# Edge features copied to PSUM by ScalarE, and VectorE's one-hots ahead of its masks, in a graph network's message step

## The edit

ScalarE gets a new step: it copies the chunk's 96 columns of edge features from `attr_s` into free columns of the chunk's bank in `ps_g`, between the distances of `hot_b` and those of `onehot`. VectorE's product reads the features there in place of `attr_s`. The load of the next features into the slot waits for the copy. In VectorE's step, `hot_a_step` for two chunks ahead moves in front of `mask_step` and `picked_a_step` for the next chunk.

```diff
         G_IN, G_FEAT, G_X = slice(0, ZW), slice(ZW, ZW + CW), slice(ZW + CW, ZW + 2 * CW)
+        ATTR = slice(ZW + 2 * CW, ZW + 2 * CW + TILES * FEAT)
...
                     load_src(bass.ds(c + SLOTS, 1), j)
+                    sp.wait_ge(s_edge, c + 1 + done)
+                    sp.sem_inc(s_start, 1)
                     load_attr(bass.ds(c + SLOTS, 1), j)
...
+                def edge_step(r, j, first):
+
+                    c = r * SLOTS + j
+                    act.wait_ge(s_attr[j], loads(layer, r))
+                    if not first:
+                        act.wait_ge(s_add, c - SLOTS + 1 + done)
+                    elif layer == 0:
+                        act.wait_ge(s_turned, NBLOCKS)
+                    else:
+                        act.wait_ge(s_backed, layer * NBLOCKS)
+                    copy(ps_g[:, j, ATTR], attr_s[j][:].rearrange("p t f -> p (t f)")).then_inc(s_edge, 1)
...
                 def hots(r, j, first):
                     far_step(r, j, first)
+                    edge_step(r, j, first)
                     dist_step(r, j, first)
...
-                def product(j, tiles):
+                def product(j, tiles, of):
                     n = tiles.stop - tiles.start
                     return v.tensor_tensor(
                         zx[j][:, tiles, 0:FEAT, :],
-                        attr_s[j][:, tiles, :].unsqueeze(3).to_broadcast([P, n, FEAT, D]),
+                        of.unsqueeze(3).to_broadcast([P, n, FEAT, D]),
                         zx[j][:, tiles, FEAT, :].unsqueeze(2).to_broadcast([P, n, FEAT, D]), ALU.mult)
...
-                    dve.wait_ge(s_attr[j], loads(layer, r))
+                    dve.wait_ge(s_edge, c + 1 + done)
...
-                    product(j, slice(0, TILES)).then_inc(s_form, 1)
+                    product(j, slice(0, TILES), ps_g[:, j, ATTR].rearrange("p (t f) -> p t f", t=TILES)) \
+                        .then_inc(s_form, 1)
...
+                    if later := ahead(r, j, last, 2):
+                        hot_a_step(*later, first and j + 2 < SLOTS)
                     if then:
                         mask_step(*then, first and j + 1 < SLOTS)
                         picked_a_step(*then, first and j + 1 < SLOTS)
-                    if then := ahead(r, j, last, 2):
-                        hot_a_step(*then, first and j + 2 < SLOTS)
```

More of the change, by code:

```diff
@@ L164, in gnn @@
         G_IN, G_FEAT, G_X = slice(0, ZW), slice(ZW, ZW + CW), slice(ZW + CW, ZW + 2 * CW)
+        ATTR = slice(ZW + 2 * CW, ZW + 2 * CW + TILES * FEAT)
+        assert ATTR.stop <= 512
         ends_row = g_sum[:, 0:2 * RUNS].rearrange("p (m r) -> p m r", m=2)
@@ L186, in gnn @@
         s_red_a, s_red_b = sem("s_red_a"), sem("s_red_b")
-        s_form, s_dist, s_onehot = sem("s_form"), sem("s_dist"), sem("s_onehot")
+        s_form, s_dist, s_onehot, s_edge = sem("s_form"), sem("s_dist"), sem("s_onehot"), sem("s_edge")
         s_place, s_g, s_gcopy, s_agg, s_add = sem("s_place"), sem("s_g"), sem("s_gcopy"), sem("s_agg"), sem("s_add")
@@ L908, in run @@
                     taken(dve, w_rows, 1)
-                    product(0, slice(0, PER_G)).then_inc(w_form, 1)
+                    product(0, slice(0, PER_G), attr_s[0][:, 0:PER_G, :]).then_inc(w_form, 1)
                     base = nc.values_load(run_i[0:1, bass.ds(c * GROUPS + g, 1)], engines=(DVE,), min_val=0,
```

## The program it belongs to

```python
# x (12500, 16), src and dst (400000,), dst sorted, edge_attr (400000, 8), all f32 but the indices
h = maximum(layernorm(x), 0)
for i in range(3):
    W = (edge_attr @ ew[i] + eb[i]).reshape(E, 16, 16)
    msg = einsum('ei,eio->eo', h[src], W)
    h = segment_sum(msg, dst, num_segments=12500) + h @ rw[i] + rb[i]
    h = relu(batchnorm(h)) if i < 2 else relu(h)
return x + h @ pred_w + pred_b
```

## The kernel as it stood

| | |
|---|---|
| time, median of 3 | 8447.27 us (8434.86 to 8457.95) |
| profiled execution: time, span | 8441.88 us, 8440.1 us |
| TensorE busy | 7658.2 us (91%) |
| VectorE busy | 6567.5 us (78%) |
| GpSimd busy | 6347.6 us (75%) |
| ScalarE busy | 5230.9 us (62%) |
| 20 matmuls of the pair (L461, `hots_b`), a chunk | 2504.8 / 783 = 3.20 us |
| 30 matmuls of the triple (L461, `hots_a`), a chunk | 3658.4 / 783 = 4.67 us |
| ScalarE's copy of 144 columns from PSUM (L575) | 0.290 us |
| VectorE's reduction of the triple (L816) | 1.153 us |
| GpSimd's gathers (L378) | 5481, 1138 ns each, idle before them 1773.2 us, 1718.5 of it put down to issue |

### One profiled run, no edit

The page is one execution under the profiler, slowest core; times in us unless marked ns, Lnnn a source line. Parts: engine busy times, 40 slices in busy tenths (PEclk is TensorE's granted clock), DMA queues, the critical chain, the costliest instruction groups (busy, mean ns, idle before and its releaser), DMA issues. The chain is left out here.

```text
span 8440.1 us, 195136 instructions
## 1 busy us (share of the span) xinstructions
PE 7658.2 (91%) x61932; PEld 6731.5 (80%) x61932; DVE 6567.5 (78%) x11187; ACT 5230.9 (62%) x15772; POOL 6347.6 (75%) x5593
## 2 busy tenths in 40 slices
PE   6999999999899999999999999989999999999998
PEld 5988888888887588888888888848888888888884
DVE  7988878888787588888888888848788888888772
ACT  5766666666665566666666666646666666666662
POOL 5777777777776577777777777747777777777771
PEclk8999999999999799999999999969999999999996
DMA  2111111111111011111111111101111111111110
GB/s 55 31 29 27 28 28 28 27 28 28 28 27 25 18 28 28 28 28 28 28 28 27 28 28 28 25 16 28 28 28 28 27 28 28 28 28 28 27 28 12
DMA packets 617664, 232.33 MB, mean 28 GB/s; under 512 B 430737, under 2 KB 616308, under 8 KB 617360
## 3 DMA queue, kind: packets, MB, share of 16 engines
q1 hardware_dynamic: 442224, 186.48, 8.5%
q0 software_dynamic: 175392, 45.25, 7.6%
HBM read 225.27 MB, written 5.94 MB: 27 GB/s over the span
## 5 line engine op out<-in xcount | busy, mean ns | idle before, releaser
L378 POOL DMA_INDIRECT zxs<-h_table,src_s x5481 | 6238.4, 1138 | 1773.2 <-issue 1718.5
L461 PE MATMUL ps_p<-h_split,hots_a 125*128 125x320 f32 x23490 | 3658.4, 313 | 307.9 <-DVE hots_a L787 307.3
L461 PEld LDWEIGHTS ps_p<-h_split,hots_a 125*128 125x128 f32 x23490 | 3454.4, 188 | 515.9 <-issue 321.9
L596 ACT ACTIVATE hots_b<-code_s,rowpart_neg 125x256 fp32r<-125x256 f16 x3915 | 1649.7, 497 | 2227.8 <-PE ps_p L461 2192.5
L461 PE MATMUL ps_p<-h_split,hots_b 125*128 125x320 f32 x15660 | 2504.8, 314 | 0.0
L461 PEld LDWEIGHTS ps_p<-h_split,hots_b 125*128 125x128 f32 x15660 | 2298.3, 188 | 175.9 <-issue 164.4
L829 DVE TENSOR_TENSOR zxs<-attr_s,zxs 128x1536 f32<-128x1536 f32 x783 | 1383.0, 1766 | 1276.0 <-DMA zxs<-h_table,src_s 1271.0
L610 ACT ACTIVATE onehot<-iota,fact_s 128x32 f32<-128x32 f32 x9396 | 2067.2, 306 | 0.0
L802 DVE TENSOR_TENSOR picked<-ps_p,masks 128x960 f32<-128x960 f32 (+1 forms) x1566 | 1540.1, 983 | 66.9 <-DVE masks L796 22.4
L787 DVE TENSOR_SCALAR hots_a<-code_s,rowpart 125x384 fp32r<-125x384 f16 x3915 | 1358.5, 413 | 2.9 <-DMA code_s<-code_table 2.8
L490 PE MATMUL ps_g<-zxs,onehot 128*32 128x144 f32 x18792 | 740.3, 290 | 416.3 <-DVE zxs L829 253.7
(11 more groups left out here) (98 smaller groups left out, 1576.0 us busy)
## 6 DMA issues: line engine op xcount, KB each, us to landing
code_s<-code_table SPq DMA_DIRECT2D x783, 156.2 KB
zxs<-h_table,src_s POOLq DMA_INDIRECT x5481
attr_s<-in_edge_attr SPq DMA_DIRECT2D x783, 48.0 KB
src_s<-in_src SPq DMA_DIRECT2D x783, 6.0 KB
fact_s<-facts_table SPq DMA_DIRECT2D x783, 9.0 KB
facts_table<-g_sum SPq DMA_DIRECT2D x1, 2349.0 KB, 7.0
h_table<-h_rows SPq DMA_DIRECT2D x3, 781.2 KB
g_sum<-in_dst SPq DMA_DIRECT2D x1, 1566.0 KB, 23.8
```

The costliest lines, as they stand in the source:

```text
L378: pool.indirect_dma_start(out=to, out_offset=None, in_=h_table, in_offset=bass.IndirectOffsetOnAxis(ap=rows[:, t:t + 1], axis=0)).then_inc ...
L461: last = mm(ps_p[:, bank, 0:PART * D], hot[:, m, k * P:(k + 1) * P], h_split[:, h, m, :], start=(m == 0 and h == 0), stop=(m == PARTS - 1 ...
L596: last = nc.scalar.activation(hot_b[:, m, :], code_s[j][:, TRIPLE * P:], ACT.Abs, bias=rowpart_neg[0:ROWS, m:m + 1])
```

## A guess before measuring

The prediction took GpSimd's gathers, about 10.0 us a chunk, as the bound, then the ScalarE-TensorE loop at 9.4 us. 783 x (10.0 - 9.4) = 470 us off 8447 gave 7977 us; it predicted 7980 us, range 7880 to 8130.

## Timing with the edit

Run time went down by 7.4%.

| | before | after |
|---|---|---|
| time, median | 8443.54 us | 7821.72 us (7820.98 to 7822.85) |
| ratio | | 0.9262, 95% interval 0.9246 to 0.9278 |
| profiled span | 8440.1 us | 7821.1 us |
| GpSimd busy | 6347.6 us | 5366.9 us |
| TensorE busy, share | 91% | 98% |

The change takes 621.8 us off, 0.79 us for each of 783 chunks.

What follows compares the result with a forecast made beforehand.

Steps and rivals of the forecast that it cites:

- The cause: VectorE's product with both inputs in SBUF stalls a GpSimd gather by 1.5 us; one input in PSUM removes it.
- 8.8 us a chunk: GpSimd's seven gathers without the stall: about 10.0 - 1.2 = 8.8 us a chunk, so GpSimd stops being the bound.
- The sum: Whole kernel: 783 chunks x (10.0 - 9.4) = 470 us off 8447, giving 7977 us.
- A chunk before: Steady part at GpSimd's pace: 1000 us hold 99.5 to 100 chunks, so about 10.0 us each.
- A chunk after: ScalarE-TensorE loop: 3.20 us of products, 5.82 distances to one-hots, 0.27 copy, 0.1 hand-overs: 9.4 us.
- the 0.27: ScalarE's new copy inside the loop with TensorE, put at 0.27 us from the table's 0.29 us for 144 columns.
- The order: VectorE's reordering takes the 1.15 us reduction from before TensorE's next triple, freeing its 0.3 us wait.
- The rival: Stall comes whatever the product reads; copy and waits add 0.1 us a chunk, 8525 us; within 0.3% 0.04, slower 0.03.

Runs made afterwards that it cites:

- run 101: Not a run's label: the first stretch of 1000 us in the run of the kernel before held 101 products.

## Afterwards

### Why the prediction was right in its mechanism and too small in its size

**The cause, right.** The prediction held that GpSimd's gathers set the pace and that VectorE's product, which read both inputs from SBUF, stalled one gather per chunk. The runs show both. With the product alone turned back to reading SBUF, everything else of the change kept, the kernel took 8440.31 us against 7821.72 with the read from PSUM, and 780 of 5481 gathers took over 1.2 us against one. (On that chip the kernel before took 8528 us; the 88 us between it and 8440 are not from the read.) With the product left as it was and one gather of seven removed, the kernel before fell to 7707.73 us although 779 gathers were still stalled: GpSimd's pace was the path. The main cause of the 622 us is the input moved to PSUM, which took the mean gather from 1138 to 959 ns, 1.25 us for seven. The estimate that GpSimd would then need 8.8 us a chunk was right: 7 x (0.959 + 0.30) = 8.81 us.

The page "SBUF — State Buffer" of the Trainium skill (section "SBUF: two separate sides") says that a VectorE operation with two SBUF inputs and a GpSimd operation that reads SBUF exclude each other. These gathers read their row numbers from SBUF, and by that rule the trace agrees for the gather that starts behind the product: 2.50 us against 0.94. For a product that starts behind a gather the trace does not show it: 0.01 us behind, the product took 1.78 us, and 1.76 otherwise.

**The sum, too small, in two terms.** The forecast was 783 x (10.0 - 9.4) = 470 us; the measured gain is 622 us. The step that failed is the size of both paces, which lie so close together that small errors weigh heavily.

- A chunk before was taken as 10.0 us, from one stretch of 1000 us with 99 to 100 products. 1000 / 99.5 is 10.05 already; that rounding is half of the error. Of five other stretches four held 98 or 99 and the first of the run 101, and from product to product the mean of the whole trace is 10.10 us. That is 0.096 x 783 = 75 us.
- A chunk after was taken as 9.4 us, from the right bound: TensorE's 20 matmuls of the pair wait for ScalarE's distances and one-hots, and these wait for the 20 matmuls before. The mean of the trace after is 9.30 us, 0.098 less, which is 77 us. ScalarE's copy is the main part: it lengthens the loop by 0.17 us, not by the 0.27 taken from a copy's full record of 0.29 us.

Together 75 + 77 = 152 us, by which the forecast of the gain missed. What the prediction took for the copy was the length of an instruction's record, where the loop pays the distance between two starts. ScalarE's records overlap: the copy is recorded with 0.23 us, and the next instruction starts 0.18 us after it.

**The order, no gain.** The prediction held that VectorE's new order frees TensorE's 0.3 us wait for the one-hots of three tiles, though no term of its sum rests on it. With the order alone the time did not fall (ratio 1.0015, interval 1.0005 to 1.0025); the wait went from 307.9 to 56.1 us, but TensorE's idle time ahead of the sums grew from 416.3 to 795.1 us. With the copy alone, in the old order, the kernel took 7819.87 us, the same as with both, and the wait was down to 54.8 us. It had been an effect of the late gathers, and no cause.

**The rival, no gain because the stall stays, was wrong.** Its 8525 us would have needed the stall to come with the product whatever it reads; with the features in PSUM none of the 837 gathers that started under a product took over 1.2 us.

**What bounds it now.** The loop between TensorE and ScalarE, by 0.15 us a chunk: with ScalarE's copy moved behind the one-hots the kernel took 7705.84 us, and TensorE was busy for 1000.00 of 1000 us. The same floor was reached when the kernel before left out a gather (7707.73 us).

**Left open.** The kernel before took 8444 us on one chip and 8528 and 8545 us on others. The traces show a stall of two lengths, most of them over 2.3 us and the others mostly under 1.5 (610 over 2.3 us in the run of 8440 us, 731 in one of 8532 us with the order alone), so the time is a matter of where the product meets the gathers. This can change within a run: with the whole change but the product reading SBUF, 1000 us of the first layer ran at 9.39 us a chunk and the next 1000 us at 10.27. What sets it, and with it the 88 us above, was not tried.

### What to carry to other kernels

Look at the engine that waits for nothing and whose equal instructions have unequal lengths, and ask what runs on the other engines under the long ones: here one gather in seven was long, up to 2.5 us, and always under the same instruction. Moving one of that instruction's inputs was worth 7%, and the copy that does it is best put where its engine is not itself in a loop. To price an instruction inserted into a queue, take the distance between starts; and take a chunk's pace from several stretches, since an error of 1% in it was an eighth of the gain.

### What the runs showed of the hardware

Who comes first matters. In the timeline of the kernel before, a gather that starts 0.01 us ahead of the product is not lengthened, and neither is the product to speak of (1.78 us against 1.76); only the next gather is, and by 0.42 us:

```profile
3021.94 0.94 POOL L378 DMA_INDIRECT zxs<-h_table,src_s  x1 [0.30 <-issue]
3021.95 1.78 DVE L829 TENSOR_TENSOR zxs<-attr_s,zxs 128x1536 f32<-128x1536 f32 x1 [2.04 <-DMA zxs<-h_table,src_s]
...
3023.18 1.36 POOL L378 DMA_INDIRECT zxs<-h_table,src_s  x1 [0.30 <-issue]
```

The long gather's end hangs on the product's end. In all four traces in which the product reads both inputs from SBUF, a gather that starts 0.05 to 1.3 us behind the product's start ends about 0.82 us after the product (0.81 to 0.84 in 779 of 780 long gathers of the kernel before). In the fence above the product ends at 3023.73 us and the gather at 3024.54; where a gather started 0.07 us behind a product and took 2.50 us, the two ends are 3002.87 and 3003.68. Those that start up to 0.045 us behind the product are not lengthened. So it looks as if the gather does nothing until the product is over and then needs most of its 0.94 us; that reading of the times is an inference. A gather under way does not hold up the product in turn: with one gather left out, 736 products started 0.2 to 0.4 us behind a gather and took 1.757 to 1.761 us.

So a stall costs from 0.4 to 1.6 us by the phase of the two engines, and a kernel bound by it is less steady: where the change was measured, four executions of the kernel before took 8435 to 8458 us, and four of the changed one 7821 to 7823.
